# Seven block products in the second matrix product of a gated expert layer, with a shorter activation

## What was changed

The 12 hidden blocks of the second product are cut in two. Blocks 6 to 11 are multiplied as before. Blocks 0 to 5 are treated as a 2x2 by 2x2 block product (token tile x three blocks, three blocks x half of the channels) that is made with seven block products instead of eight, from sums of the hidden blocks and sums of the weight blocks which VectorE makes. One bank (a) takes four of the seven products in turn; VectorE reads it, and the bank b, while they still accumulate. The weight sums are made once for each expert, in unit 0 and before the fourth piece of unit 6. The activation is rewritten as h * (KO + NCK / (1 + min(e, BIG))), where ScalarE makes e as an exponential and a square; the gelu is written over the hidden units in place. The order of VectorE's work in a step, the place of the layer norm in the last step, and the loads of the next mixer's small weights move as well.

```diff
+            def down0(u):
+                ...
+                s3 = [HS3[0][:, 0], HS3[1][:, 0], HS3[1][:, 1]]
+                left = [blocks(h[:, low, tile[0]]), blocks(h[:, high, tile[0]]), s3, blocks(h[:, high, tile[1]]),
+                        blocks(HS0), blocks(HS1), blocks(h[:, low, tile[1]])]
+                right = [W2[:, low, col[0]], W2[:, high, col[0]], W2[:, high, col[1]], W2T[2], W2T[0], W2T[1],
+                         W2[:, low, col[1]]]
+                bank_d, bank_b, bank_c, bank_a = (fill("V", ("f2", u, i)) for i in "dbca")
+                n = 4 * u
+                def product(i, b, begin=False, end=True):
+                    for e in range(3):
+                        last = mm(b[0:T, 0:HALF], left[i - 1][e], right[i - 1][:, e, :], begin and e == 0, end and e == 2,
+                                  share=True)
+                    return last
+                def rest(tt, half, b, begin=False):
+                    for m in range(6, HM):
+                        last = mm(b[0:T, 0:HALF], h[:, m, tile[tt]], W2[:, m, col[half]], begin and m == 6, m == HM - 1,
+                                  share=True)
+                    last.then_inc(v_filled, 1)
+                product(1, bank_a, True).then_inc(down_filled, 1)
+                pe.wait_ge(hidden_sums, u + 1)
+                pe.wait_ge(w2_sums, u // 5 + 1)
+                product(5, bank_b, True).then_inc(down_filled, 1)
+                rest(1, 1, bank_d, True)
+                pe.wait_ge(down_read, n + 1)
+                product(6, bank_a).then_inc(down_filled, 1)
+                pe.wait_ge(down_read, n + 2)
+                product(3, bank_b, False, False)
+                rest(0, 1, bank_b)
+                pe.wait_ge(down_read, n + 3)
+                product(7, bank_a).then_inc(down_filled, 1)
+                product(2, bank_c, True, False)
+                rest(0, 0, bank_c)
+                pe.wait_ge(down_read, n + 4)
+                product(4, bank_a, False, False)
+                rest(1, 0, bank_a)
...
-                    for i in range(4):
-                        tt, half = divmod(i, 2)
-                        b = fill("V", ("f2", u - 1, i))
-                        for m in range(HM):
-                            last = mm(b[0:T, 0:HALF], HB[(u - 1) % 2][:, m, tt * T:(tt + 1) * T],
-                                      W2[:, m, half * HALF:(half + 1) * HALF], m == 0, m == HM - 1)
-                        last.then_inc(v_filled, 1)
+                    down0(u - 1)
...
-            pe.wait_ge(m1w[0], 16)
+            pe.wait_ge(m1w[0], 32)
...
-                act.activation(EB, HB[u % 2], ACT.Gelu).then_inc(gelu_made, 1)
+                act.activation(HB[u % 2], HB[u % 2], ACT.Gelu).then_inc(gelu_made, 1)
...
                 def expo(i):
-                    act.wait_ge(clamped, 6 * u + i + 1)
-                    act.activation(EB[:, 2 * i:2 * i + 2, :], TB[:, 2 * i:2 * i + 2, :], ACT.Exp).then_inc(expd, 1)
+                    n = 6 * u + i
+                    if n >= 2:
+                        act.wait_ge(exp_read, n - 1)
+                    act.wait_ge(a_drained, A_AT[("f1", u, i)] + 1)
+                    x = EB[n % 2]
+                    act.activation(x, HB[u % 2][:, 2 * i:2 * i + 2, :], ACT.Exp, scale=SCL[:, e:e + 1]).then_inc(act_step, 1)
+                    own[0] += 1
+                    act.wait_ge(act_step, own[0])
+                    act.activation(x, x, ACT.Square, bias=MISH[:, e:e + 1]).then_inc(expd, 1)
...
             def ratio(u, i):
                 e = u // 5
...
-                now(dve.tensor_scalar(t_, x, c(MISH), c(CC), ALU.mult, ALU.add))
-                ins = dve.tensor_tensor(t_, t_, x, ALU.mult)
+                dve.tensor_scalar(t_, EB[n % 2], BIG, 1.0, ALU.min, ALU.add).then_inc(exp_read, 1)
+                dve.wait_ge(exp_read, n + 1)
+                now(dve.reciprocal(t_, t_))
+                now(dve.tensor_scalar(t_, t_, c(NCK), c(KO), ALU.mult, ALU.add))
+                ins = dve.tensor_tensor(t_, t_, h, ALU.mult)
                 if i == 5:
                     ins.then_inc(t_made, 1)
                     dve.wait_ge(t_made, u + 1)
                 else:
-                    now(ins)
-                now(dve.tensor_scalar(t_, t_, c(CC), None, ALU.add))
-                now(dve.reciprocal(t_, t_))
-                now(dve.scalar_tensor_tensor(t_, t_, c(NCK), h, ALU.mult, ALU.mult))
-                now(dve.scalar_tensor_tensor(t_, h, c(KO), t_, ALU.mult, ALU.add))
+                    step(ins)
+            def weight2_sums(e):
+                dve.wait_ge(f2_loaded[e], 16)
+                w11, w12, w21, w22 = (W2[:, 3 * i:3 * i + 3, j * HALF:(j + 1) * HALF] for i in range(2) for j in range(2))
+                now(dve.tensor_tensor(W2T[0], w12, w11, ALU.subtract))
+                now(dve.tensor_tensor(W2T[1], w22, W2T[0], ALU.subtract))
+                step(dve.tensor_tensor(W2T[2], w21, W2T[1], ALU.subtract))
+                now(dve.tensor_tensor(w12, w22, w12, ALU.subtract))
+                dve.engine_nop().then_inc(w2_sums, 1)
+            def sums_of_hidden(u):
+                h = HB[u % 2]
+                a11, a12, a21, a22 = (h[:, 3 * j:3 * j + 3, i * T:(i + 1) * T] for i in range(2) for j in range(2))
+                now(dve.tensor_tensor(HS0, a21, a22, ALU.add))
+                step(dve.tensor_tensor(HS1, HS0, a11, ALU.subtract))
+                now(dve.tensor_tensor(a21, a11, a21, ALU.subtract))
+                step(dve.tensor_tensor(HS3[0], a12[:, 0:1], HS1[:, 0:1], ALU.subtract))
+                now(dve.tensor_tensor(HS3[1], a12[:, 1:3], HS1[:, 1:3], ALU.subtract))
+                dve.engine_nop().then_inc(hidden_sums, 1)
+            def add_down(u, name, tt, half, ready, done):
+                e, c = divmod(u, 5)
+                dve.wait_ge(*ready)
+                o = XN[0:T, 2 * c + tt, half * HALF:(half + 1) * HALF]
+                dve.scalar_tensor_tensor(o, down[name][0:T, 0:HALF], GATE[0:T, e:e + 1], o,
+                                         ALU.mult, ALU.add).then_inc(done, 1)
+            def add_part(u, i, name, tt, half):
+                add_down(u, name, tt, half, (down_filled, 4 * u + i), down_read)
+            def add_bank(u, name, tt, half):
+                add_down(u, name, tt, half, (v_filled, V_AT[("f2", u, name)] + 1), v_drained)
...
             for u in range(11):
                 if u < 10:
+                    for i in range(4):
+                        if (u, i) == (6, 3):
+                            weight2_sums(1)
+                        ratio(u, i)
+                if u > 0:
+                    down = {x: bank(("f2", u - 1, x)) for x in "dbca"}
+                    add_part(u - 1, 1, "a", 0, 0)
+                    add_part(u - 1, 2, "b", 1, 1)
+                if u < 10:
+                    ratio(u, 4)
+                if u > 0:
+                    dve.wait_ge(down_read, 4 * u - 2)
+                    add_bank(u - 1, "d", 1, 1)
+                    add_part(u - 1, 3, "a", 0, 1)
+                if u < 10:
+                    ratio(u, 5)
+                if u > 0:
+                    dve.wait_ge(down_read, 4 * u - 1)
+                    add_bank(u - 1, "b", 0, 1)
+                    dve.wait_ge(v_drained, V_AT[("f2", u - 1, "d")] + 1)
+                    add_part(u - 1, 4, "a", 1, 1)
+                if u < 10:
                     e = u // 5
-                    for i in range(6):
-                        clamp(u, i)
-                        if i > 0:
-                            ratio(u, i - 1)
-                    ratio(u, 5)
                     dve.wait_ge(gelu_made, u + 1)
-                    dve.scalar_tensor_tensor(HB[u % 2], EB, KG[:, e:e + 1], TB, ALU.mult, ALU.add).then_inc(act_made, 1)
-
+                    dve.scalar_tensor_tensor(HB[u % 2], HB[u % 2], KG[:, e:e + 1], TB, ALU.mult, ALU.add).then_inc(act_made, 1)
                     dve.wait_ge(act_made, u + 1)
+                if u < 10:
+                    sums_of_hidden(u)
                 if u == 0:
                     last_bias()
-                if u >= 7:
+                    weight2_sums(0)
+                if u == 10:
+                    pair_residual(3)
+                if 7 <= u < 10:
                     pair_residual(u - 7)
                 if u == 10:
                     pair_next(3)
                 if u > 0:
...
+                    add_bank(u - 1, "c", 0, 0)
+                    add_bank(u - 1, "a", 1, 0)
+                    dve.wait_ge(down_read, 4 * u)
+                if u < 5:
+                    add_bias(u)
                 if u >= 6:
                     pair_output(u - 6)
...
-            row_load(1, "mix1_bo", m1_small)
-            row_load(2, "mix1_bk", m1_small)
-            row_load(3, "mix1_bv", m1_small)
-
             def mixer_load(t):
                 if t == 7:
                     sp.wait_ge(act_made, 10)
-                    load(WQ, w["mix1_wq"], m1w[0])
```

(59 more changed lines are left out.)

## The computation

```python
_ACTS = [_gelu, jax.nn.silu, _mish, _gelu]
pooled = x.mean(axis=1)
logits = pooled @ router_w.T + router_b
top_v, top_i = jax.lax.top_k(logits, TOP_K)               # TOP_K = 2
gates_k = jax.nn.softmax(top_v, axis=-1)
h = jnp.einsum('bld,edh->belh', x, w1) + b1[None, :, None, :]
h = jnp.stack([_ACTS[i](h[:, i]) for i in range(e)], axis=1)
out = jnp.einsum('belh,ehd->beld', h, w2) + b2[None, :, None, :]
y = jnp.einsum('be,beld->bld', gate, out) + x
mu = y.mean(axis=-1, keepdims=True)
var = ((y - mu) ** 2).mean(axis=-1, keepdims=True)
return (y - mu) * jax.lax.rsqrt(var + LN_EPS) * ln_g + ln_b
```

## The kernel as it stood

| | |
|---|---|
| three timed executions | 2624.4, 2626.75, 2624.5 us |
| profiled execution: its own time / span | 2625.9 / 2624.1 us |
| TensorE busy | 2554.6 us, 97% |
| VectorE busy | 1586.3 us, 60% |
| ScalarE busy | 769.3 us, 29% |
| expert layer, first record of the first product | 1010.39 us |
| turning of the layer's result for the next mixer begins | 1626.99 us |

### One profiled run, no edit

The page is one execution under the profiler, slowest core; times in us unless marked ns, Lnnn a source line. Parts: engine busy times, 40 slices in busy tenths (PEclk is TensorE's granted clock), DMA queues, the critical chain, the costliest instruction groups (busy, mean ns, idle before and its releaser), DMA issues.

```text
span 2624.1 us, 26650 instructions
## 1 busy us (share of the span) xinstructions
PE 2554.6 (97%) x10594; PEld 1815.0 (69%) x10594; DVE 1586.3 (60%) x2708; ACT 769.3 (29%) x1291; POOL 346.9 (13%) x197
## 2 busy tenths in 40 slices
PE   7999999999999997999999999999999999999999
PEld 4667667658966996777777775565755786556676
DVE  4456471789948996988888998254342561341422
ACT  1143343006733763222222221430002331332000
POOL 0888888000000000000000000000000000000000
PEclk9999999999999998999999999999999999999999
DMA  9232313543020406000120003100450100213201
GB/s 257 26 43 14 50 2 50 140 157 114 20 80 27 110 1 215 1 0 1 72 102 0 24 24 122 64 1 1 119 160 18 37 1 1 64 36 126 87 24 59
DMA packets 139168, 160.74 MB, mean 61 GB/s; under 512 B 96618, under 2 KB 108484, under 8 KB 137516
## 3 DMA queue, kind: packets, MB, share of 16 engines
q1 hardware_dynamic: 68323, 158.60, 19.5%
q0 software_dynamic: 70720, 0.43, 2.8%
HBM read 122.75 MB, written 35.87 MB: 60 GB/s over the span
## 4 chain that ended last, share of the span: by engine, by line
PE 52%; DVE 7%; ACT 2%; issue 1%; DMA 0%; SPq 0%; DVEq 0%; ACTq 0%
PE psum L521 51%; DVE arena L1864 2%; DVE arena L1865 1%; DVE arena L1866 1%; PE psum L532 0%; DVE arena L1857 0%; ACT arena L1126 0%; ACT arena L1131 0%; ACT arena L1015 0%; DVE arena L1519 0%; DVE arena L1930 0%; DVE arena L1361 0%; DVE arena L1863 0%; DVE arena L1856 0%; DVE arena L1889 0%
## 5 line engine op out<-in xcount | busy, mean ns | idle before, releaser
L521 PE MATMUL psum<-arena 128*125 128x384 f32 (+12 forms) x9762 | 2453.4, 413 | 33.9 <-DMA arena<-in_ffn_w 7.2
L521 PEld LDWEIGHTS psum<-arena 128*125 128x125 f32 (+3 forms) x9762 | 1719.4, 188 | 744.1 <-issue 134.7
L2279 POOL DMA_INDIRECT count_matrix<-arena x170 | 342.2, 2013 | 121.5 <-DVE arena L1458 59.6
L1864 DVE RECIPROCAL arena<-arena 128x500 f32<-128x500 f32 x60 | 196.7, 3278 | 2.1
L1613 DVE CUSTOM_DVE_ANT_0 arena<-arena 125x1250 bf16<-125x1250 bf16 (+1 forms) x100 | 139.2, 1458 | 11.7 <-DMA arena<-source_rows 7.1
L2289 POOL MEMSET arena<- 125x60 f32 x1 | 0.2, 211 | 1039.6 <-PE psum L521 1039.6
L1698 DVE TENSOR_TENSOR arena<-arena 125x1250 f32<-125x1250 f32 x80 | 116.3, 1453 | 12.9 <-ACT arena L1108 12.2
L1105 ACT ACTIVATE arena<-arena 125x1250 f32<-125x1250 f32 x80 | 106.9, 1336 | 54.5 <-PE psum L521 54.3
L1701 DVE SCALAR_TENSOR_TENSOR arena<-arena 125x1250 f32<-125x1250 f32 x80 | 116.9, 1461 | 2.8
L1015 ACT ACTIVATE arena<-psum 128x250 f32<-128x250 f32 (+1 forms) x102 | 40.6, 495 | 231.4 <-PE psum L532 230.9
L1248 ACT ACTIVATE arena<-psum,arena 128x250 f32<-128x250 f32 x120 | 49.3, 465 | 199.0 <-PE psum L521 199.0
(11 more groups left out here) (226 smaller groups left out, 1437.2 us busy)
## 6 DMA issues: line engine op xcount, KB each, us to landing
arena<-in_ffn_w SPq DMA_DIRECT2D x3, 4608.0 KB, 14.8
residual<-arena SPq DMA_DIRECT2D x30, 336.0 KB
arena<-residual SPq DMA_DIRECT2D x30, 336.0 KB
arena<-target_rows SPq DMA_DIRECT2D x12, 610.4 KB
arena<-in_gat_w SPq DMA_DIRECT2D x3, 2304.0 KB, 10.9
arena<-residual SPq DMA_DIRECT2D x10, 672.0 KB
residual<-arena SPq DMA_DIRECT2D x10, 672.0 KB
count_matrix<-arena SPq DMA_DIRECT2D x2, 3125.0 KB, 26.5
```

Of the source, the lines that this page charges most:

```text
L521: return pe.matmul(o, lhsT, rhs, start=start, stop=stop, skip_group_check=share)
L1864: now(dve.reciprocal(t_, t_))
L2279: pool.indirect_dma_start(counts[k], bass.IndirectOffsetOnAxis(ap=IDX_I[0:T, c:c + 1].bitcast(U32), axis=0), COUNT_I[0:T, c:c + 1], None, ...
```

## Timing with the edit

Slower: a run takes 0.65% more time than it did.

The changed kernel takes 2642.07 us (median of 4, 2640.03 to 2645.68) beside 2624.7 us of the kernel before (median of 4): a ratio of 1.0065, interval 1.0052 to 1.0079. It is slower by 17.4 us; the forecast was 2629 us with a range up to 2638. The profiled execution took 2643.38 us, its span is 2641.6 us.

What follows compares the result with a forecast made beforehand. The prediction took TensorE to bound the kernel in the first expert layer; its terms, -19.5 + 17 + 2 + 3 + 2 = +4.5 us, gave 2629 us, range 2614 to 2638.

Steps and rivals of the forecast that it cites:

- 30 products fewer are worth 19.5 us: First expert layer, TensorE: 3 of 48 products per unit drop, 30 in all, saving 19.5 us, all on the path.
- 17 us of wait in unit 1: Unit 1: VectorE's first bank read comes only near 1097 us, TensorE waits from 1080 on, 17 us idle.
- A slow start behind that wait, 2 us: Behind unit 1's idle stretch: TensorE starts slowly, as the first product did after 7.16 us of idleness; 2 us added.
- The last unit, 3 us of wait and 2 us for the late slice of the query weight: Last unit: no first product hides VectorE's layer-norm work, 3 us of wait; later-loaded last query-weight slice, 2 us more.
- the middle units: Middle units: sums and four more bank reads return about 5 us per unit to VectorE; bank reads come in time.
- The other side: Unit 1: VectorE reaches the first bank read before TensorE, nearly all of 19.5 us stays, 2609 us; chance of faster 0.20.

## Looking back

### Why the prediction was right about the wait and wrong about the time

The main cause: in unit 1, the second of the layer's ten steps, VectorE, which works in the order written, makes the first expert's weight sums and then four of the six pieces of the activation (19.7 us) before it reads the first bank that TensorE needs again. TensorE idles 16.06 us, and runs at half its clock behind it. With nothing changed but the order of VectorE's work in that unit, the wait was gone and the time fell from 2642.07 to 2629.9 us (ratios to the kernel before 1.0065 and 1.0014). That wait, three smaller ones and the slow clock behind them outweigh the 19.5 us that the seven products save.

- **30 products fewer are worth 19.5 us: right.** A record of 384 columns takes 0.3243 us before and 0.3242 us after in stretches without waits, though sums stand in for blocks and VectorE reads banks between their parts; with most of the waits taken away the kernel took 2618.01 us, 7.3 us under the kernel before. The Trainium skill ("PSUM — Partial Sum Buffer", section The four PSUM rules) says that the hardware allows a synchronised read of a partial sum in the middle of a group; the trace agrees, with no price on a record.
- **17 us of wait in unit 1: right**, 16.06 + 0.86 us measured, by the chain that was named: the gelu behind the third piece, then blend, sums, bias, four pieces (4.93 us each, 5.0 estimated), first read. That VectorE was the limit, and not the exponentials that feed it, was shown by moving 5.4 us of weight sums into its idle time: the wait fell from 16.06 to 11.64 us, and the 0.86 us ahead of it went. The Trainium skill ("TensorE: Matmul & The Clock Gate", section Architectural detail: the array is 16× 32×32, not 1× 128×128) says that VectorE's queue is strictly first in, first out; that run agrees: with 5.4 us less ahead of the read, 5.3 us of wait went.
- **A slow start behind that wait, 2 us: the step that failed most.** The forecast counted it once, by the slow records at the start of the first product; here it stood behind each of the three long waits. The granted clock fell to about one half behind the waits of 16.06, 4.82 and 6.13 us, and the slow records cost 8.1 us in all: 5.7 us on those of 384 columns and 2.4 us on the query product. That it is the clock was shown at the longest: with TensorE given useless products through the long wait the clock stayed at 1.00, and the same 1152 records took 291.39 us and not 294.08. The Trainium skill ("TensorE: Matmul & The Clock Gate", section What's actually happening) says that the throttled clock is the default and that activity releases it; the trace agrees, with 8 records in the 5 us behind the wait and 16 in the next 5.
- **The last unit, 3 us of wait and 2 us for the late slice of the query weight: the right places, half the size.** The waits measured 4.82 and 6.13 us, 4.2 and 5.4 us more than in the kernel before. The forecast put the first to VectorE's layer norm without saying what TensorE would wait for: it was the ring of five banks, where bank a of the last unit is the bank c of the unit before, unread behind the layer norm until 1604.6 us; with that read and the last unit's first two put ahead of the layer norm the wait was gone. The load of the slice stood in its queue behind the residual tiles until 1641.8 us, though it could have been issued at about 1623. Issued then, it held up nothing, but 2.42 us came back at the next wait in line, that for the bias constants, and the time was 2637.11 us (ratio 1.0043).
- **Unit 6 was left out.** The second expert's weight sums, 5.4 us ahead of the fourth piece, made TensorE wait 1.97 us; the forecast let the middle units pass without any wait.
- **The other side**, that VectorE would reach the first bank read of unit 1 before TensorE and leave nearly all of the 19.5 us, did not happen: VectorE came 16 us late. The forecast's 2609 us for this case keeps 15.5 of the 19.5 us, and it does not say where the other 4 go. With the order of VectorE's work changed in unit 1 and in the last unit, and the slice of the query weight loaded earlier, the kernel took 2618.01 us, a ratio of 0.9973 (0.9961 to 0.9984). That is 8 to 10 us above what the sum of these three had promised; 8.5 us of it are waits that stayed or came anew and the clock behind them.

In sum: the forecast had +24 us against -19.5; measured are 28.5 us of further waits and 8.1 us of slow records against the same -19.5. Of the 12.6 us between the two sums, 6.1 are the slow records, 4.6 the last unit and the query weight, and 2.0 unit 6. About 1 us of the slow records on the 384 columns lies outside the stretches behind the long waits, and the clock's share was isolated at the wait of unit 1 alone. No run has the seven products without the shorter activation, so what each of the two does by itself is not shown.

### What to carry to other kernels

Fewer products on the bound engine pay only if the engine that reads their parts gets there in time: for each new read, write down what that engine must finish first, in its own order, and look hardest at the first unit, the last unit and those with one-time work, since the steady units fitted here at once. Price a new wait of the matrix engine as its length and, where it runs to several microseconds, some 2 to 3 us more for the clock behind it (2.7, 2.2 and 2.4 us here, behind 16.06, 4.82 and 6.13 us). A load whose place comes free late should be queued by when its place is free, not where its neighbours stand.

### What the runs showed of the hardware

Waits of some 2 us differ in what they cost. Behind a wait of 1.97 us in unit 6 the granted clock stayed at 1.00, the level of 2.4 GHz, in the changed kernel, and behind one of 2.42 us in the query product, with the slice of its weight loaded earlier, it stayed there too (13 records in 5 us, as without a wait). Behind the same wait in unit 6, 1.98 us, with VectorE's bank reads put first in unit 1, it fell to 0.66 for 5 us (9 records), and so it did behind one of 2.56 us in unit 2 (11 records). What decides between them was not tried.
